# Key rows by TensorE, a gather ring of eight, and clears and scatters moved in the edge stage of a graph network

### What does this kernel compute?

```python
edge_index = jnp.stack([src, dst])
h = jnp.maximum(_layernorm(x), 0.0)
# layer 0: a weight for each edge from a small MLP, then a normalized sum over edges
edge_feat = jnp.concatenate([h[src], h[dst]], axis=-1)
g = jax.nn.gelu(edge_feat @ mlp_w1 + mlp_b1, approximate=False)
ew = jax.nn.sigmoid(g @ mlp_w2 + mlp_b2)[:, 0]           # and 1 for a second set of loops
deg = segment_sum(ew, dst); dinv = rsqrt(deg)
x = x + (segment_sum((h @ conv_w)[src] * (dinv[src] * ew * dinv[dst])[:, None], dst) + conv_b)
# layers 1, 2, 3: two, one and three sums of table[src] over dst, with matmuls, biases, ReLUs around them
h = jnp.maximum(_layernorm(x), 0.0)
x = x + layer1(h); ...
x = x + layer2(h); ...
x = x + layer3(h)
```

### What was edited?

- The key rows no longer go through HBM. TensorE transposes a column of keys, read as if it were 128 equal columns, into PSUM, four tiles in a batch and three batches in a ring; VectorE compares out of PSUM, and its second constant operand is read from SBUF.
- The ring of gathered rows has eight places.
- The adjacency is cleared in halves of a block (25 and 24 chunks of columns), one half at every second group, over the whole edge stage; before, a whole block went out at every second group.
- No scatter stands between the gathers; all 208 groups come after the last one, and after the last clear.
- Some semaphores are merged.

```diff
-RING = 6
+RING = 8
-KEYS = 3
+KEY_BATCH = 4
+KEY_RING = 3
+ZERO_C = 25
...
+        def zeroings(w, half):
+            c0, c1 = (0, ZERO_C) if half == 0 else (ZERO_C, DB)
+            return [(a, b) for a, b in ((c0, w), (w + 1, c1)) if a < b] if c0 <= w < c1 else [(c0, c1)]
...
-        def load_keys(eng, n):
-            after(eng, compared, RUN_TILES * (n - KEYS + 1))
-            eng.dma_start(key_row[:, n % KEYS, :, :].rearrange("p t e -> p (t e)"),
-                          key_list[n * RUN_TILES:(n + 1) * RUN_TILES, :].rearrange("t e -> (t e)").partition_broadcast(P)
-                          ).then_inc(key_row_in[n % KEYS], 16)
...
-                for n in runs_begun(g + 3) if g + 3 < GROUPS else ():
-                    load_keys(sp, n)
-                w = g // 2
-                if g % 2 == 0 and w < DB:
-                    if w > 0:
-                        sp.dma_start(adj_rows[w, :, 0:w * P], zero16[:, 0:w * P]).then_inc(zeroed, 16)
-                    sp.dma_start(adj_rows[w, :, w * P:(w + 1) * P], ident16[:, :]).then_inc(zeroed, 16)
-                    if w < DB - 1:
-                        sp.dma_start(adj_rows[w, :, (w + 1) * P:DB * P], zero16[:, 0:(DB - 1 - w) * P]).then_inc(zeroed, 16)
-                elif g % 2 == 0 and w < BLOCKS:
-                    sp.dma_start(adj_rows[w, :, 0:DB * P], zero16[:, :]).then_inc(zeroed, 16)
+                w = g // 4
+                if g % 2 == 0 and w < BLOCKS:
+                    for c0, c1 in zeroings(w, g // 2 % 2):
+                        sp.dma_start(adj_rows[w, :, c0 * P:c1 * P], zero16[:, 0:(c1 - c0) * P]).then_inc(zeroed, 16)
+                    if g % 4 == 0 and w < DB:
+                        sp.dma_start(adj_rows[w, :, w * P:(w + 1) * P], ident16[:, :]).then_inc(zeroed, 16)
...
-            begun = 0
             for g in range(GROUPS):
                 gather(g)
-                if g >= 2 * BLOCKS + 12 and g % 3 == 0:
-                    if begun == 0:
-                        pool.wait_ge(zeroed, 16 * ZEROINGS)
-                    scatter(begun)
-                    begun += 1
-            for g in range(begun, SCATTERS):
+            pool.wait_ge(zeroed, 16 * ZEROINGS)
+            for g in range(SCATTERS):
                 scatter(g)
...
+            def spread_keys(g):
+                while batches[0] * KEY_BATCH < min(COLS, COLS * (g + 2) // GROUPS):
+                    b = batches[0]
+                    batches[0] += 1
+                    after(pe, compared, KEY_BATCH * (b - KEY_RING + 1))
+                    for i in range(KEY_BATCH):
+                        t = b * KEY_BATCH + i
+                        last = nc.tensor.transpose(ps_key[b % KEY_RING][:, i, :], key[:, t:t + 1].to_broadcast([P, P]), ident[:, :])
+                    last.then_inc(keys_spread, 1)
...
-            pipeline(GROUPS, [(4, sum_degrees), (1, dst_half), (0, turn_onehots)])
+            pipeline(GROUPS, [(4, sum_degrees), (1, dst_half), (0, turn_onehots), (0, spread_keys)])
...
-                if r == 0:
-                    dve.wait_ge(key_row_in[n % KEYS], 16 * (n // KEYS + 1))
+                if t % KEY_BATCH == 0:
+                    dve.wait_ge(keys_spread, t // KEY_BATCH + 1)
                 after(dve, compared, t - 1)
-                nc.vector.scalar_tensor_tensor(same[r % 2][:, 0:1, :], key_row[:, n % KEYS, r:r + 1, :], key[:, t:t + 1],
-                                               ps_weight[:, CROSS - 1:CROSS, :], ALU.is_equal, ALU.mult,
+                nc.vector.scalar_tensor_tensor(same[r % 2][:, 0:1, :], ps_key[t // KEY_BATCH % KEY_RING][:, t % KEY_BATCH:t % KEY_BATCH + 1, :], key[:, t:t + 1],
+                                               first_weight[:, CROSS - 1:CROSS, :], ALU.is_equal, ALU.mult,
                                                accum_out=count[:, batch % 2, r * S + i:r * S + i + 1]).then_inc(compared, 1)
```

More of the change, by code:

```diff
@@ L158, in build @@
     edge_list = [nc.dram_tensor(n, (TPAD, P), i32, kind="Internal").ap() for n in ("src_list", "dst_list")]
-    key_list = nc.dram_tensor("key_list", (KPAD, P), f32, kind="Internal").ap()
     adj = nc.dram_tensor("adj", (BLOCKS * P << ROW_BITS, 1), f16, kind="Internal").ap()
@@ L208, in build @@
         assert at + P <= DB * P // 2
-        key_row = room[:, 0:KEYS * RUN].rearrange("p (r t e) -> p r t e", r=KEYS, t=RUN_TILES)
-        assert KEYS * RUN <= DB * P // 2
         slots = sb("slots", [P, SLOT_RING, P], f32r)
@@ L231, in build @@
         src_of = sb("src_of", [P, KPAD], i32, early)
-        zero16 = sb("zero16", [P, DB * P], f16, early)
+        zero16 = sb("zero16", [P, ZERO_C * P], f16, early)
         ident16 = sb("ident16", [P, P], f16, early)
@@ L280, in build @@
         dst_nat = weight
-        key_rows = place_n[:, :].bitcast(f32).rearrange("p (c j) -> p c j", c=TC)
         with ExitStack() as turned:
@@ L339, in build @@
             "p r (s e) -> p r s e", s=S)
-        ps_weight = ps[:, 2 * BANK:2 * BANK + CROSS * P].rearrange("p (t e) -> p t e", t=CROSS)
+        ps_key = [ps[:, b * BANK:(b + 1) * BANK].rearrange("p (t e) -> p t e", t=KEY_BATCH) for b in (2, 3, 7)]
         ps_mlp = ps[:, 4 * BANK:6 * BANK].rearrange("p (r s m) -> p r s m", r=2, m=MH)
@@ L353, in build @@
         ps_runs = ps_changes
-        ps_keys = ps[:, 4 * BANK:4 * BANK + KPAD]
         ps_carry_b = ps[:, 6 * BANK:6 * BANK + SLOTS]
@@ L382, in build @@
         steps_set = sem("steps_set")
-        x_in = [sem(f"x_in{k}") for k in range(len(X_PIECES))]
+        x_in = [sem(f"x_in{k}") for k in range(2)]
         node_weights_in = sem("node_weights_in")
@@ L387, in build @@
         roots_set = sem("roots_set")
-        node_own = sem("node_own")
         node_fed = sem("node_fed")
@@ L413, in build @@
         low_stored = sem("low_stored")
-        inverses_split = sem("inverses_split")
         inverses = sem("inverses")
@@ L427, in build @@
         keys_set = sem("keys_set")
[L428 to L431, removed]
+        keys_spread = sem("keys_spread")
         deduped = sem("deduped")
@@ L492, in build @@
         CLEARING = 20
-        ZEROINGS = 3 * DB - 2 + len(SETS) + 1
+        def zeroings(w, half):
+            c0, c1 = (0, ZERO_C) if half == 0 else (ZERO_C, DB)
+            return [(a, b) for a, b in ((c0, w), (w + 1, c1)) if a < b] if c0 <= w < c1 else [(c0, c1)]
+        ZEROINGS = sum(len(zeroings(w, half)) for w in range(BLOCKS) for half in range(2)) + DB + 1
         block = ctx.enter_context(nc.Block())
@@ L505, in counted @@
             return range(COLS * g // GROUPS, COLS * (g + 1) // GROUPS)
-        def runs_begun(g):
-            return [t // RUN_TILES for t in counted(g) if t % RUN_TILES == 0]
-        def load_keys(eng, n):
-            after(eng, compared, RUN_TILES * (n - KEYS + 1))
-            eng.dma_start(key_row[:, n % KEYS, :, :].rearrange("p t e -> p (t e)"),
-                          key_list[n * RUN_TILES:(n + 1) * RUN_TILES, :].rearrange("t e -> (t e)").partition_broadcast(P)
-                          ).then_inc(key_row_in[n % KEYS], 16)
         def windows(g, engine):
@@ L573, in _ @@
             for k, (b0, b1) in enumerate(X_PIECES):
-                sp.dma_start(x[:, b0:b1, :], a["x"][b0 * P:b1 * P, :].rearrange("(b p) d -> p b d", p=P)).then_inc(x_in[k], 16)
+                sp.dma_start(x[:, b0:b1, :], a["x"][b0 * P:b1 * P, :].rearrange("(b p) d -> p b d", p=P)).then_inc(x_in[k // 2], 16)
             sp.wait_ge(pads_set, 3)
@@ L623, in _ @@
                 sp.wait_ge(onehot_kept[j], 16 * len(range(j, GROUPS, HELD)))
-            sp.wait_ge(inverses_split, 1)
+            sp.wait_ge(inverses, PARTS + 3)
             for g in range(GROUPS):
@@ L837, in weigh @@
                 last.then_inc(onehots, 1)
-            act.wait_ge(inverses_split, 1)
+            act.wait_ge(inverses, PARTS + 3)
             for g in range(GROUPS):
@@ L993, in _ @@
             pe.wait_ge(keys_set, 1)
-            for c in range(TC):
-                last = nc.tensor.transpose(ps_keys[:, c * P:(c + 1) * P], key[:, c * P:(c + 1) * P], ident[:, :])
-            last.then_inc(keys_turned, 1)
+            pe.wait_ge(first_parts, MC)
+            pe.wait_ge(node_taken, MC)
+            batches = [0]
+            def spread_keys(g):
[7 more added lines that the diff above has]
+                    last.then_inc(keys_spread, 1)
+            spread_keys(-1)
             def turn_onehots(g):
@@ L1050, in _ @@
             pe.wait_ge(degrees_set, 1)
-            pipeline(GROUPS, [(4, sum_degrees), (1, dst_half), (0, turn_onehots)])
+            pipeline(GROUPS, [(4, sum_degrees), (1, dst_half), (0, turn_onehots), (0, spread_keys)])
             add_no_degrees(False)
-            pe.wait_ge(inverses_split, 1)
+            pe.wait_ge(inverses, PARTS + 3)
             pipeline(GROUPS, [(0, spread_inverses), (2, sum_rows)])
@@ L1208, in invert_roots @@
                 link(nc.vector.reciprocal(node_rstd[:, b0:b1], node_rstd[:, b0:b1]))
-            for k in range(2):
```

(10 more changed lines are left out.)

### What does the profiler show before the change?

One profiled execution on the slowest core, in us unless ns is written; L12 is line 12 of the kernel. 1 busy time (PEld: TensorE's weight loads), 2 busy tenths in 40 slices (PEclk: granted clock), 3 DMA queues, 4 the chain that ended last, 5 costly groups with the idle time before them and its releaser, 6 DMA issues.

```text
span 4549.4 us, 88025 instructions
## 1 busy us (share of the span) xinstructions
PE 3121.4 (69%) x26717; PEld 2892.0 (64%) x26717; DVE 2522.5 (55%) x11482; ACT 2115.2 (46%) x3978; POOL 2347.4 (52%) x2044
## 2 busy tenths in 40 slices
PE   4344444433333336766599694986999999999999
PEld 3233333322222225655599694986999999999999
DVE  6555555544444459999822231458666655555444
ACT  1122211111111125555599684965555666666665
POOL 3555656677777778888888888822111100000111
PEclk7555555555555559999899897999999999999999
DMA  4888888655555559999599695953666677777887
GB/s 124 275 294 289 295 290 295 186 139 124 125 131 137 127 125 231 235 236 231 109 236 254 150 232 117 236 160 106 197 227 230 225 255 256 242 256 255 257 276 231
DMA packets 628725, 954.67 MB, mean 210 GB/s; under 512 B 192650, under 2 KB 451057, under 8 KB 623152
## 3 DMA queue, kind: packets, MB, share of 16 engines
q1 hardware_dynamic: 451824, 840.25, 57.6%
q0 software_dynamic: 171904, 107.02, 15.0%
q10 hardware_dynamic: 4544, 1.77, 0.2%
HBM read 754.44 MB, written 194.32 MB: 209 GB/s over the span
## 4 chain that ended last, share of the span: by engine, by line
PE 34%; another core or an unknown queue 20%; POOL 18%; issue 12%; DVE 9%; DMA 4%; ACT 3%; SPq 0%; ACTq 0%; DVEq 0%; POOLq 0%
PE ps L1091 28%; POOL adj L723 17%; DMA adj<-count,place 3%; PE ps L1133 1%; DVE same L1337 1%; ACT wide L901 1%; POOL rows L715 1%; PE ps L1011 1%; ACT gelu L808 1%; DVE onehot_b L1365 1%; ACT tanh_half L813 1%; PE ps L1145 1%; DMA pieces<-adj 1%; PE ps L1142 1%
## 5 line engine op out<-in xcount | busy, mean ns | idle before, releaser
L1091 PE MATMUL ps<-tab,wide 128*128 128x256 f32 x14945 | 1935.4, 287 | 127.9 <-DVE summed_f L1525 105.9
L1091 PEld LDWEIGHTS ps<-tab,wide 128*128 128x128 f32 x14945 | 1839.4, 192 | 134.5 <-DVE summed_f L1525 110.8
L901 ACT CAST wide<-pieces 128x896 fp32r<-128x896 f16 x1497 | 1344.2, 938 | 512.5 <-PE ps L1091 377.2
L723 POOL DMA_INDIRECT adj<-count,place x832 | 1312.0, 1577 | 255.3 <-issue 240.4
L715 POOL DMA_INDIRECT rows<-table,src_of x880 | 843.0, 958 | 516.7 <-issue 246.6
L1011 PE MATMUL ps<-dst_mlp,onehot_t 128*128 x2640 | 367.3, 232 | 683.1 <-ACT onehot_t L803 404.9
L1011 PEld LDWEIGHTS ps<-dst_mlp,onehot_t 128*128 128x128 bf16 x2640 | 274.9, 104 | 765.6 <-issue 705.4
L803 ACT COPY onehot_t<-ps 128x512 bf16<-128x512 bf16 x220 | 128.7, 585 | 1318.4 <-remote 1150.3
L1657 DVE CAST wide<-pieces 128x896 fp32r<-128x896 f16 x603 | 368.6, 624 | 250.2 <-PE ps L1091 249.3
L757 POOL DMA_DIRECT2D out<-x_rows x49 | 26.7, 544 | 888.0 <-DVE x_rows L1622 880.2
L836 ACT ACTIVATE onehot<-plain,norm 128x128 f32<-128x128 bf16 x880 | 281.0, 390 | 226.8 <-DVE norm L1443 116.1
(11 more groups left out here) (256 smaller groups left out, 3825.4 us busy)
## 6 DMA issues: line engine op xcount, KB each, us to landing
pieces<-adj SPq DMA_DIRECT2D x527, 448.0 KB
pieces<-adj SPq DMA_DIRECT2D x297, 672.0 KB
h_rows<-rows SPq DMA_DIRECT2D x220, 256.0 KB
rows<-h_rows SPq DMA_DIRECT2D x220, 256.0 KB
spare_sum<-key_list SPq DMA_DIRECT2D x104, 512.0 KB
pieces<-adj SPq DMA_DIRECT2D x155, 224.0 KB
onehot_list<-onehot_b SPq DMA_DIRECT2D x220, 128.0 KB
low_row<-low_list SPq DMA_DIRECT2D x220, 128.0 KB
```

What stands on the lines that cost most here:

```text
L723: nc.gpsimd.indirect_dma_start(out=adj[:, :], out_offset=bass.IndirectOffsetOnAxis(ap=place[:, k:k + 1], axis=0), in_=count16[:, k:k + 1], ...
L901: nc.scalar.copy(to, of).then_inc(cast_act, 1)
L1091: last = nc.tensor.matmul(ps_sum[u % 3], wide[:, t % SUB_RING, c - c0, :], tab[q % 2][:, c, :, :].rearrange("p t d -> p (t d)"), start=(c ...
```

### What were the times without the change?

| | us |
|---|---|
| median of 3 timed runs (4553.29 to 4555.94) | 4555.59 |
| profiled execution | 4551.16 |
| its span | 4549.4 |
| PE busy | 3121.4 (69%) |
| DVE busy | 2522.5 (55%) |
| POOL busy | 2347.4 (52%) |
| ACT busy | 2115.2 (46%) |
| first and last start of a gather (L715) | 95.9, 1649.3 |
| first and last start of a scatter (L723) | 881.0, 2974.5 |
| in the chain that ended last: POOL at L723 | 17% of the span |
| in that chain: PE at L1091 | 28% of the span |

### Did it help?

The kernel now needs 5.6% more time.

The changed kernel takes 4809.04 us (median of 8 runs, 4803.36 to 4815.66) against 4555.18 us for the kernel before on the same chip (8 runs, 4551.96 to 4557.78): 1.0558 times as long, 95% interval 1.0547 to 1.0570. That is 254 us slower, where 170 us faster was forecast.

A forecast was written before the change was run, and what follows sets the result against it. GpSimd was taken as the bound: gathers end at 95.9 + 1090 + 30 = 1216 us, last clear about 20 later, scatters at 1236 + 1567 = 2803, 173 earlier than before. Likeliest 4385 us, range 4340 to 4470.

The forecast's parts named there:

- 206 us of waiting: GpSimd in the gathers, waiting 205.6 us for VectorE to free the ring: most should go, 30 us left.
- the gathers' end at 1216 us: End of the gathers on GpSimd: 95.9 + 1090 of busy and issue time + 30 of waiting = 1216.
- the time moves with the last scatter: After the last scatter 1573 us remain, dense products the change does not touch; scatters would end at 2803, 173 earlier.
- The price of a scatter: Scatters on GpSimd: 1.884 us each wherever they stand, all together 1567 us; moving them removes none.
- GpSimd's waits would go with the traffic and with a longer ring: Gathers: key rows (53 MB) leave the traffic, clears spread, two groups more to land; most of 206 us goes.
- added their busy time to TensorE's: TensorE, edge groups: 3.8 transposes, at most 2.2 us, beside about 2.7 now, under GpSimd's pace.
- The last clear: Between gathers and scatters: the last clear lands about 20 us after the gathers end, at 1236.
- clears under every gather: Slower case: clears slow gathers to 6.7 us a group, kernel about 4735 us; slower by over 0.2% 0.07 altogether.
- TensorE waiting on VectorE's comparisons: Slower case: this wait slows gathers to 6.7 us a group, kernel about 4735 us; slower by over 0.2% 0.07 altogether.
- 4.95 us: GpSimd's busy and issue time for the gathers of one group, 1090 us in all.

### Why was the prediction wrong?

The prediction took GpSimd as the bound, forecast that most of its 206 us of waiting would go, and put the gathers' end at 1216 us, the last scatter near 2800 and the kernel at 4385 us. It took 4809 us.

- That the time moves with the last scatter was right. The last scatter started 253 us later than before, the kernel took 254 us more, and from the last scatter's start to the end of the span it needs 1574 us, as before (1575).
- The price of a scatter was right: 1.884 us forecast, 1.89 measured.
- **The step that failed is that GpSimd's waits would go with the traffic and with a longer ring.** They rose from 206 to 460 us, by 254, about as much as the kernel lost. The traffic did fall, from 290 to 170 GB/s. The waits were never for it: with the scatters alone moved, the gathers kept the same 6.2 us a group at 0.88 and at 0.60 of the DMA engines' time, and with the key rows loaded again, a ring of eight gave 6.2 us like a ring of six. The trace of the kernel before had this already: its last clear goes out at 807.7 us and its first scatter at 881.0, and between them, with the DMA engines at 0.60, eight groups from 819.3 to 871.0 took 6.5 us each, no less than the 6.3 us at 0.87.
- **The main cause of the slowdown is the place of the transposes, not their cost.** The prediction added their busy time to TensorE's and found it under GpSimd's pace; that is a sum of loads, while the loop is bound by an order. TensorE makes the key rows last in its group, just far enough for VectorE's next group; VectorE compares them between the steps of making weights; TensorE begins its next group with these weights. Each waits for the other once a group, and the group takes 7.0 us. VectorE, which before had waited 7 us in all for key rows, waited 760; about half of that, 377 us, lies after the recorded end of the transposes, so the order costs this much together with the late hand-overs told of below. With the rows made one group earlier, the one edit, the kernel took 4626 us, 1.021 times the time before in place of 1.056. With the key rows loaded from HBM again, and all else of the change kept, it took 4621 us, 1.020 times. So 3.5 to 3.6 of the 5.6 per cent, 160 to 165 us, lie in that order.
- Some 75 us more are the move of the scatters. Put behind the last gather in the kernel before, with nothing else changed, they made it 1.017 times as long (4607 us against 4534 on the same chip). The prediction held that a scatter costs the same wherever it stands; but 132 of them, 249 us, had stood between gathers, and with the kernel 73 us longer, taking them out gave back only some 176 us. The gathers have waits of their own, which the scatters had partly filled: GpSimd's wait for VectorE rose from 206 to 282 us in that run. The last clear, now at the end of the gathers, costs some 20 us more, as forecast: the scatters wait 29 us for it in the changed kernel, and 21 us in the one with the key rows a group earlier. The longer ring gave nothing that can be seen: with the ring and the clears of the change, but the key rows from HBM, the kernel took 14 us more than with the scatters alone moved (4621 against 4607 us), less than its scatters wait for the last clear. These parts, 160 to 165, 75 and some 20 us, account for the 254.
- A slower kernel was named, with two causes: clears under every gather, or TensorE waiting on VectorE's comparisons, at 6.7 us a group and 4735 us. All ways to a slower kernel together were given a chance of 7 in 100. What happened is near to the second, at 7.0 us, only that the comparisons were late because they waited for TensorE's own transposes. The first is not borne out: with the same clears, and the key rows a group earlier, a group took 6.2 us.
- What kept the gathers from 4.95 us, once the key rows were in time, was not seen ahead either. Not the traffic, not the ring, and not TensorE's register loads (with constants in their place the pace went from 6.19 to 6.15 us). With half the indirect gathers replaced by one plain load of the same bytes a group took 3.80 us and the kernel 4095 us, so it comes with the indirect gathers themselves: eight in a row on GpSimd, 9.7 us, and then 2.8 us of waiting until VectorE has freed the ring. Whether their issue on GpSimd or the landing of their rows makes it stays open. The Trainium skill says on the page DMA: Bandwidth & Descriptors, section SWDGE vs HWDGE vs iDMA, that the descriptors of a DMA issued from GpSimd are computed by GpSimd's own cores, in software. The trace agrees in so far as each gather keeps GpSimd for 0.95 us.

### What carries over to other kernels?

When work moves from a DMA into an engine's fixed order, ask first which engine's next step it now stands between, and give it a lead of a whole round; a sum of busy times says nothing about that. Before counting an engine's idle time as free to be won, look whether it has the same length in stretches with and without the suspected cause: here the pace of the gathers between the last clear and the first scatter, 6.5 us a group, would have told:

```profile
815.00:880.00 65.00, 27.45 (x200) 20.14 (x200) 34.54 (x213) 11.10 (x30) 38.77 (x42) 0.50 0.60 177
```

That is the kernel before from 815 to 880 us: in order TensorE's matmuls and weight loads, VectorE, ScalarE and GpSimd busy, TensorE's granted clock, the DMA engines' share and GB/s. And work that fills another's waits is cheap where it stands; moving it out gives back less than its price.

### What did the runs show of the hardware?

In these runs, while GpSimd issues indirect gathers one after the other, the signals of TensorE can reach the other engines late. In the changed kernel TensorE's turn of the one-hots is recorded to its end at 607.40 and its key rows to 608.26; ScalarE, which needs the first and waits for TensorE alone, starts at 611.89, and VectorE, which needs the second, at 611.95. GpSimd's last gather before that ended at 609.71. It is not so each time: the next turn ends at 616.82, and ScalarE starts 0.04 us later, though GpSimd had begun to gather again at 614.88. The Trainium skill says on the page Perfetto Trace Analysis, section Summary: the profiler window per engine type, that TensorE's recorded end is an estimate and that the way of its signal is hidden from the profile. That fits: nothing in the records themselves shows the 3.7 us between 608.26 and 611.95, only the engines that wait do.

In all runs with four gathers a group these delays stand beside a pace of 6.15 us or more; with two gathers and a plain load VectorE, ScalarE and TensorE run at 3.80 us a group, and the same hand-over, from TensorE's turn of the one-hots to ScalarE, is prompt:

```profile
602.96 0.58 PE L989 MATMUL ps<-ident_b,onehot_b 128*128 128x128 bf16 x4
...
603.58 0.58 ACT L777 COPY onehot_t<-ps 128x512 bf16<-128x512 bf16 x1 [2.49 <-PE ps L989]
```

The turn ends at 603.54, and ScalarE starts at 603.58. In none of the 220 groups of that run does ScalarE's copy start over 1 us after the turn's recorded end. With four gathers a group it does so in 186 groups of the kernel before, in 89 of the changed kernel, and in 203 of the changed kernel with the key rows a group earlier. Whether the gathers hold the signals, and by what way, no run here shows. Taking the register loads out of TensorE's stream did not end the delays.
